# Forty fillers ahead of the L work, R squared and the root's table before it, last quarter of L before the high powers of R

## The chip, the cores and the metric

One Trainium2 chip, eight cores, each with its own engines: TensorE (PE), VectorE (DVE), ScalarE (ACT), GpSimd (POOL) and SyncE (SP), which issues the transfers here. Every core runs the same program on two of the 16 batches; nothing passes between cores. The metric is the time on the device in microseconds of the slowest core, as the median of several runs.

## The reference

```python
# _L0_gnn_ref and what is around it (B=16, N=512, D=128, 8 steps)
h = jnp.maximum(_layernorm(x, axis=-1), 0.0)           # x0
...
x0 = x                                                 # the h above
h = jnp.einsum('bnd,ed->bne', x, fc_in_w) + fc_in_b
alph = jax.nn.sigmoid(alpha_train)[:, None]
w_eff = w * jnp.clip(d, 0.0, 1.0) @ w.T
for _ in range(8):                                     # dt = 1/8
    ax = jnp.einsum('nm,bmd->bnd', adj_mx, h)
    f = alph * 0.5 * (ax - h) + h @ w_eff - h + x0
    h = h + dt * f
...
x = x + h
```

The shapes: x is (16, 512, 128), adj (512, 512), the two weight matrices (128, 128). All in fp32.

## The kernel before

Each step is linear, so the kernel writes it as h -> L h + h R + dt x0, with L (512 x 512, from adj and the gate) acting on nodes and R = dt w_eff acting on features. Since L and R act on different sides, eight steps are put together as four "giant" steps with L squared (L2T in the code) and a sum of terms: powers of R up to R^8, matrices C (sums of R's powers with binomial factors), the products q = x0 C + Z C (Z = L x0) and four rounds S <- L^2 S + q. The first S uses FR = F R^n with F the input layer's matrix.

fp32 values go through TensorE as pairs: a rounded high part (`L_hi`, made by a ScalarE copy) and a remainder (`L_lo`, a subtraction on VectorE or GpSimd); a product is three matmuls (`product`, L351 to L354). Nodes are four blocks of 128 rows; L is built and used in four quarters ("shells") as adj arrives in four transfers. The order on each engine is written out by hand, one program per engine, tied by semaphores. What matters here:

- TensorE (L487 on): 20 fillers (`warm_up`, L356: a 128 x 128 bf16 matmul of zeros into a bank that is not used yet), w_eff = the first product (L490), 6 fillers, R squared (`powers_of_r(1, ...)`, L363), 2 fillers, then quarter 0 of L transposed (`transpose_l(0)`, L389), the product for R^3 and R^4, `transpose_l(1)`, the part of L squared of quarter 0 (`l2_part`, L397 to L403), `transpose_l(2)`, `l2_part(1)`, the product for R^5 to R^8, `transpose_l(3)`, `l2_part(2)`, `fr(0)`, x0 transposed, then `l2_last` for the last quarter, which needs `LT_lo` of quarter 3.
- ScalarE (L298 on): copies R's powers out of PSUM (L244), makes part of L's first quarter (L266, once adj is there), and per quarter the two high parts `L_hi` (L257) and `LT_hi` (L259). Between quarters 1 and 2 it runs a dummy square root (L305), which loads the table of the root, then F_hi, R_hi (L249).
- GpSimd (L206 on): `L_lo` per quarter (L208), after quarter 1 `F_lo` and `R_lo` (L202), later the second `R_lo`, `Rb` (L221) and more.
- VectorE (L644 on): gate, L's quarters (`make_l`, L541 to L547), `LT_lo` (`lt_low`, L531), statistics of the layer norm (L558 to L684), four Newton operations (L688 to L694), `normalize(0)` (L564), the first nine C terms (`add_c`, L635), `lt_low(3)`, `normalize(1)`, more terms, low parts of x0, of L squared and of S, the other C terms, and `C_lo` of the odd C (L730), for which the first q product on TensorE waits.

The wait that ends in the last: `pe.wait_ge(C_odd_lo_set, 1)` (L520), after step 0, ahead of `make_q`.

Of the kernel before, what the change touches and what calls it, by code (L numbers as in the profile page):

```python
# [28 lines left out]
ACT = mybir.ActivationFunctionType  # L29
# [8 lines left out]
GIANT = STEPS // 2  # L38

WARM_UP = 20  # L40
WARM_R, WARM_R2 = 6, 2


def shell_blocks(t_count):
# [4 lines left out]
def build(nc, x_rows, adj_blocks, columns, matrices, fc_b, out):  # L49
# [6 lines left out]
    with ExitStack() as ctx:  # L56
        def sb(name, shape, dt=F32):
            return ctx.enter_context(nc.sbuf_tensor(name, shape, dt))
# [21 lines left out]
        ones, unused = sb("ones", [P, 1]), sb("unused", [P, 2])  # L80
# [155 lines left out]
        def _(act):  # L236
# [5 lines left out]
            def powers_of_r(n, lo, hi):  # L242
                act.wait_ge(R_done, n)
                nc.scalar.activation(R[:, lo:hi + 1, :], ps_tp[1][:, 0:(hi + 1 - lo) * P], ACT.Copy).then_inc(R_set, 1)  # L244

            def r_high(n):
                act.wait_ge(R_set, 3 + n)
                four = slice(1 + 4 * n, 5 + 4 * n)
                nc.scalar.activation(R_hi[:, four, :], R[:, four, :], ACT.Copy).then_inc(R_hi_set, 1)  # L249

            def fr(n):
                act.wait_ge(FR_done, n + 1)
                nc.scalar.activation(FR[:, 1 + 4 * n:5 + 4 * n, :], ps_tp[1][:], ACT.Copy).then_inc(FR_set, 1)

            def split_l(k):
                act.wait_ge(L_set if k < T - 1 else L_T_set, k + 1)
                nc.scalar.activation(L_hi[:, k], L[:, k], ACT.Copy).then_inc(L_hi_set, 1)  # L257
                act.wait_ge(LT_done, k + 1)
                nc.scalar.activation(LT_hi[:, k, :], ps_st[k % 2][:], ACT.Copy).then_inc(LT_hi_set, 1)  # L259

            def make_l0():

                act.wait_ge(shell_in[0], 16)
                act.wait_ge(gate_set, 1)
                for r in range(T - 2, T):
                    ins = nc.scalar.activation(L[:, r, 0, :], adj_sb[:, T + r - 1, :], ACT.Copy, scale=gate[:, r:r + 1])  # L266
                ins.then_inc(L_act_set, 1)
# [25 lines left out]
            def s_high(s, t):  # L293

                act.wait_ge(S_set, T * s + t + 1)
                nc.scalar.activation(S_hi[(s + 1) % 2][:, t], S[:, t], ACT.Copy).then_inc(S_hi_set, 1)  # L296

            powers_of_r(1, 1, 1)  # L298
            make_l0()
            powers_of_r(2, 2, 2)  # L300
            split_l(0)
            powers_of_r(3, 3, 4)
            split_l(1)

            nc.scalar.activation(unused[:, 1:2], ones[:], ACT.Sqrt)  # L305
            act.wait_ge(mats_in, 16)
            nc.scalar.activation(F_hi[:], fc_sb, ACT.Copy).then_inc(F_hi_set, 1)
            r_high(0)
            split_l(2)
            act.wait_ge(ln_chain, 5)  # L310
            nc.scalar.activation(std[:], var_eps[:], ACT.Sqrt).then_inc(std_set, 1)
            powers_of_r(4, 5, 8)
            r_high(1)
            split_l(3)
            fr(0)
            x0T_high(0)
            x0_high(0)
# [32 lines left out]
        def _(pe):  # L350
            def product(o, a, b, start, stop):  # L351
                nc.tensor.matmul(o, a[0], b[0], start=start, stop=False)  # L352
                nc.tensor.matmul(o, a[0], b[1], start=False, stop=False)  # L353
                return nc.tensor.matmul(o, a[1], b[0], start=False, stop=stop)  # L354

            def warm_up(count):  # L356
                for _ in range(count):
                    nc.tensor.matmul(ps_acc[T - 1][:, 0:P], warm[:], warm[:], start=True, stop=True)

            def powers_of_r(n, by, lo, hi):  # L360

                pe.wait_ge(R_set, n)
                nc.tensor.matmul(ps_tp[1][:, 0:(hi + 1 - lo) * P], R[:, by, :], R[:, lo:hi + 1, :],  # L363
                                 start=True, stop=True).then_inc(R_done, 1)

            def high_powers_of_r():

                pe.wait_ge(R_lo_set, 1)
                product(ps_tp[1][:], (R_hi[:, 4, :], R_lo[:, 4, :]), (R_hi[:, 1:5, :], R_lo[:, 1:5, :]), True,
                        True).then_inc(R_done, 1)  # L370
# [11 lines left out]
            def transpose_l(k):  # L382

                pe.wait_ge(L_T_set, k + 1)
                pe.wait_ge(L_act_set, 1)
                if k >= 2:
                    pe.wait_ge(LT_lo_set, k - 1)
                for r in range(T):
                    ins = nc.tensor.transpose(ps_st[k % 2][:, r * P:(r + 1) * P], L[:, r, k, :], ident[:])  # L389
                ins.then_inc(LT_done, 1)  # L390

            def l2_part(k):

                pe.wait_ge(LT_hi_set, k + 1)
                pe.wait_ge(L_hi_set, k + 1)
                for m in range(T):
                    nc.tensor.matmul(ps_acc[m][:], L_hi[:, k, m, :], LT_hi[:, k, :], start=(k == 0), stop=False)  # L397
                pe.wait_ge(LT_lo_set, k + 1)
                for m in range(T):
                    nc.tensor.matmul(ps_acc[m][:], L_hi[:, k, m, :], LT_lo[:, k, :], start=False, stop=False)  # L400
                pe.wait_ge(L_lo_set, k + 1)
                for m in range(T):
                    nc.tensor.matmul(ps_acc[m][:], L_lo[:, k, m, :], LT_hi[:, k, :], start=False, stop=False)  # L403
# [87 lines left out]
            pe.wait_ge(ident_set, 1)  # L491
            warm_up(WARM_R)
            powers_of_r(1, 1, 1, 1)
            warm_up(WARM_R2)
            transpose_l(0)
            powers_of_r(2, 2, 1, 2)
            transpose_l(1)
            l2_part(0)
            transpose_l(2)
            l2_part(1)  # L500
            high_powers_of_r()
            transpose_l(3)
            l2_part(2)
            fr(0)
            transpose_x0(0)
# [23 lines left out]
        def _(dve):  # L529
            def lo_part(lo, full, hi):  # L530
                return nc.vector.tensor_tensor(lo, full, hi.bitcast(F32), ALU.subtract)  # L531
# [19 lines left out]
            def lt_low(k):  # L551
                dve.wait_ge(LT_hi_set, k + 1)
                lo_part(LT_lo[:, k, :], ps_st[k % 2][:], LT_hi[:, k, :]).then_inc(LT_lo_set, 1)
# [7 lines left out]
            def normalize(b):  # L561
                for t in range(T):
                    i = b * T + t
                    ins = nc.vector.tensor_scalar(normed[:, b, t, :], xs[:, b, t, :], mean[:, i:i + 1], rstd[:, i:i + 1],  # L564
                                                  ALU.subtract, ALU.mult)
                ins.then_inc(normed_set, 1)
# [55 lines left out]
            def in_turn(*lists):  # L622
                return [term for n in range(max(map(len, lists))) for terms in lists for term in terms[n:n + 1]]
# [4 lines left out]
            def add_c(terms):  # L628

                for k, matrix, factor in terms:  # L630
                    if k in last_of_k:
                        dve.wait_ge(C_chain, last_of_k[k])
                    c_k = C[:, k % 2, GIANT - 1 - k // 2, :]
                    so_far = c_k if k in last_of_k else dt_ident[:]
                    nc.vector.scalar_tensor_tensor(c_k, matrix, factor, so_far, ALU.mult, ALU.add).then_inc(C_chain, 1)  # L635
                    added[0] += 1
                    last_of_k[k] = added[0]
# [61 lines left out]
            f_term = [c_terms(k)[-1:] for k in range(STEPS)]  # L699
            dve.wait_ge(dt_ident_set, 1)  # L700
            dve.wait_ge(R_set, 4)
            add_c(in_turn(r_terms[4], r_terms[6], r_terms[2]))
            lt_low(3)
            normalize(1)
            dve.wait_ge(FR_set, 1)
            add_c(f_term[4] + f_term[6])
# [83 lines left out]
```

## Time and profile before

| | us |
|---|---|
| median of 3 runs (77.80 to 78.72) | 78.45 |
| profiled execution, span of the slowest core (core 4) | 76.2 |
| spans of the eight cores | 74.9 to 76.2 |
| TensorE busy in core 4 | 66.1 (87%) |
| VectorE busy in core 4 | 54.6 (72%) |
| ScalarE, GpSimd busy in core 4 | 30.4, 20.3 |

The span runs from a core's first to its last instruction; the time of a run has some 2.3 us more around it. Times in rows are microseconds from the start of the span. A row of the timeline merges instructions of a kind that follow each other; "x4" is how many. PE rows are matmuls, PEld rows the loading of weights beside them. Ends of matmuls are modelled: from the start of one to the start of the next is what one costs, and a group's last one shows a tail of about 0.2 us. The granted clock is given as a share of 2.4 GHz, and 0.50 is 1.2 GHz.

### The profile page before, as it was taken

Reading aid. Unit: us, or ns where it says so; the run is one execution under the profiler, and the core shown is the slowest. Engines: PE = TensorE matmul, PEld = TensorE weight load, DVE = VectorE, ACT = ScalarE, POOL = GpSimd, SP = SyncE. Lnnn points to the kernel's source line nnn. Section 1 sums busy time; section 2 is a strip of 40 time slices with the busy share of each in tenths; the row PEclk is TensorE's granted clock in tenths of the full one; section 3 lists DMA queues with packets and bytes.
Section 4 is the critical chain, followed back from the end, with each engine's and each line's share of the span. In section 5 each row is a group of like instructions: output and inputs, shape, how many; then the busy total and the mean of one; then the engine's idle time right before and its main releaser. Section 6 shows DMA issues by size and latency. Waiting matters only on the chain.

```text
span 76.2 us, 1132 instructions; the slowest of 8 cores (74.9 to 76.2 us)
## 1 busy us (share of the span) xinstructions
PE 66.1 (87%) x399; PEld 58.4 (77%) x399; DVE 54.6 (72%) x144; ACT 30.4 (40%) x65; POOL 20.3 (27%) x36
## 2 busy tenths in 40 slices
PE   4960099999998199999999999999999999999950
PEld 4850088788885188988899978888899999999940
DVE  1400469999899998989999999958976492492440
ACT  6210469932373428998993200102202260260000
POOL 5270065592049900092004300303302000000000
PEclk9999655599999999999999999999999999999999
DMA  0968720000000000000000000000000000000052
GB/s 15 141 168 278 275 89 1 0 0 0 0 4 0 0 0 9 0 0 0 4 0 0 0 0 9 0 0 0 0 0 0 0 0 9 0 0 0 0 180 95
DMA packets 1877, 2.43 MB, mean 32 GB/s; under 512 B 208, under 2 KB 1360, under 8 KB 1872
## 3 DMA queue, kind: packets, MB, share of 16 engines
q1 hardware_dynamic: 1872, 2.36, 11.3%
q8 instruction: 3, 0.05, 0.3%
q14 instruction: 2, 0.02, 0.1%
HBM read 1.84 MB, written 0.52 MB: 31 GB/s over the span
## 4 chain that ended last, share of the span: by engine, by line
PE 76%; DMA 10%; DVE 7%; issue 2%; ACT 2%; SPq 1%; DVEq 0%
PE ps_acc L352 11%; PE ps_acc L354 11%; PE ps_acc L353 11%; DMA adj_sb<-adj_blocks 10%; PE ps_tp L352 6%; PE ps_tp L354 6%; PE ps_tp L353 6%; DVE C L635 5%; PE ps_acc L397 3%; PE ps_st L389 3%; PE ps_acc L400 3%; PE ps_st L354 3%; PE ps_st L353 3%; PE ps_st L352 3%; PE ps_acc L403 2%; PE ps_tp L434 2%
## 5 line engine op out<-in xcount | busy, mean ns | idle before, releaser
L296 ACT ACTIVATE S_hi<-S 128x256 fp32r<-128x256 f32 x12 | 5.0, 418 | 19.7 <-DVE S L610 19.7
L354 PE MATMUL ps_acc<-S_hi,L2T_lo 128*128 128x256 f32 x32 | 9.1, 284 | 0.0
L352 PE MATMUL ps_acc<-S_hi,L2T_hi 128*128 128x256 f32 x32 | 9.1, 284 | 0.0
L353 PE MATMUL ps_acc<-S_lo,L2T_hi 128*128 128x256 f32 x32 | 9.0, 282 | 0.0
L208 POOL TENSOR_TENSOR L_lo<-L,L_hi 128x512 fp32r<-128x512 f32 x4 | 5.3, 1328 | 10.1 <-ACT L_hi L257 10.1
L635 DVE SCALAR_TENSOR_TENSOR C<-R,C 128x128 f32<-128x128 f32 x21 | 7.7, 414 | 0.1
L531 DVE TENSOR_TENSOR S_lo<-S,S_hi 128x256 fp32r<-128x256 f32 (+1 forms) x14 | 7.2, 523 | 0.3 <-ACT S_hi L296 0.3
L389 PE MATMUL ps_st<-ident,L 128*128 128x128 f32 x16 | 3.3, 348 | 4.2 <-ACT L L266 4.2
L389 PEld LDWEIGHTS ps_st<-ident,L 128*128 128x128 f32 x16 | 2.6, 182 | 4.9 <-DVE L L544 4.4
L233 POOL TENSOR_TENSOR xq<-q,xs 128x256 f32<-128x256 f32 x4 | 2.9, 736 | 12.2 <-DVE q L600 12.2
L353 PEld LDWEIGHTS ps_acc<-S_lo,L2T_hi 128*128 128x128 f32 x32 | 6.1, 189 | 0.0
L352 PEld LDWEIGHTS ps_acc<-S_hi,L2T_hi 128*128 128x128 f32 x32 | 6.1, 189 | 0.0
L354 PEld LDWEIGHTS ps_acc<-S_hi,L2T_lo 128*128 128x128 f32 x32 | 6.0, 188 | 0.0
L541 DVE SCALAR_TENSOR_TENSOR L<-adj_sb,gate,diag_blocks 128x128 f32<-128x128 f32 x4 | 2.4, 601 | 4.9 <-DMA adj_sb<-adj_blocks 4.9
L352 PE MATMUL ps_tp<-S_hi,L2T_hi 128*128 128x256 f32 x16 | 4.6, 285 | 0.0
L354 PE MATMUL ps_st<-S_hi,L2T_lo 128*128 128x256 f32 x16 | 4.6, 285 | 0.0
L354 PE MATMUL ps_tp<-S_hi,L2T_lo 128*128 128x256 f32 x16 | 4.5, 284 | 0.0
L610 DVE TENSOR_TENSOR S<-ps_acc,q 128x256 f32<-128x256 f32 x6 | 2.5, 424 | 2.8 <-PE ps_acc L354 2.6
L352 PE MATMUL ps_st<-S_hi,L2T_hi 128*128 128x256 f32 x16 | 4.5, 283 | 0.0
L353 PE MATMUL ps_st<-S_lo,L2T_hi 128*128 128x256 f32 x16 | 4.5, 282 | 0.0
L353 PE MATMUL ps_tp<-S_lo,L2T_hi 128*128 128x256 f32 x16 | 4.5, 281 | 0.0
L397 PE MATMUL ps_acc<-LT_hi,L_hi 128*128 128x512 f32 x12 | 4.4, 499 | 0.0
(158 smaller groups left out, 186.2 us busy)
## 6 DMA issues: line engine op xcount, KB each, us to landing
xs<-x_rows SPq DMA_DIRECT2D x2, 256.0 KB, 7.7
out<-y SPq DMA_DIRECT2D x4, 128.0 KB, 2.0
adj_sb<-adj_blocks SPq DMA_DIRECT2D x1, 448.0 KB, 7.4
adj_sb<-adj_blocks SPq DMA_DIRECT2D x1, 320.0 KB, 7.7
adj_sb<-adj_blocks SPq DMA_DIRECT2D x1, 192.0 KB, 7.7
mats<-matrices SPq DMA_DIRECT2D x1, 128.0 KB, 7.7
cols<-columns SPq DMA_DIRECT2D x1, 67.0 KB, 1.9
adj_sb<-adj_blocks SPq DMA_DIRECT2D x1, 64.0 KB, 7.5
```

What stands on the lines that cost most here:

```text
L208: nc.gpsimd.tensor_tensor(L_lo[:, k], L[:, k], L_hi[:, k].bitcast(F32), ALU.subtract).then_inc(L_lo_set, 1)
L233: nc.gpsimd.tensor_tensor(xq[:, t], q[:, t, :, GIANT - 1, :], xs[:, :, t, :], ALU.add).then_inc(xq_set, 1)
L296: nc.scalar.activation(S_hi[(s + 1) % 2][:, t], S[:, t], ACT.Copy).then_inc(S_hi_set, 1)
L352: nc.tensor.matmul(o, a[0], b[0], start=start, stop=False)
L353: nc.tensor.matmul(o, a[0], b[1], start=False, stop=False)
L354: return nc.tensor.matmul(o, a[1], b[0], start=False, stop=stop)
L389: ins = nc.tensor.transpose(ps_st[k % 2][:, r * P:(r + 1) * P], L[:, r, k, :], ident[:])
L397: nc.tensor.matmul(ps_acc[m][:], L_hi[:, k, m, :], LT_hi[:, k, :], start=(k == 0), stop=False)
L531: return nc.vector.tensor_tensor(lo, full, hi.bitcast(F32), ALU.subtract)
L541: ins = nc.vector.scalar_tensor_tensor(L[:, s, s, :], adj_sb[:, at, :], gate[:, s:s + 1], diag_blocks[:, s, :], ALU.mult, ALU.add)
L610: nc.vector.tensor_tensor(S[:, t], step_rows(s, t), q[:, t, :, s, :], ALU.add).then_inc(S_set, 1)
L635: nc.vector.scalar_tensor_tensor(c_k, matrix, factor, so_far, ALU.mult, ALU.add).then_inc(C_chain, 1)
```

## The change

The 2 fillers ahead of quarter 0 become 40. The product for R^3 and R^4 stands ahead of them on TensorE, and ScalarE copies R squared out before it touches L. The dummy root, and with it the table load, comes ahead of R's first copy. The transposes of the last quarter come ahead of the product for R^5 to R^8; ScalarE's copies and VectorE's `lt_low(3)` for it move ahead of R^5 to R^8 and of the C terms. No work is added but 38 fillers, and none is dropped.

```diff
--- before.py
+++ after.py
@@ -38,7 +38,7 @@
 GIANT = STEPS // 2
 
 WARM_UP = 20
-WARM_R, WARM_R2 = 6, 2
+WARM_R, WARM_R2 = 6, 40
 
 
 def shell_blocks(t_count):
@@ -295,23 +295,23 @@
                 act.wait_ge(S_set, T * s + t + 1)
                 nc.scalar.activation(S_hi[(s + 1) % 2][:, t], S[:, t], ACT.Copy).then_inc(S_hi_set, 1)
 
+            nc.scalar.activation(unused[:, 1:2], ones[:], ACT.Sqrt)
             powers_of_r(1, 1, 1)
+            powers_of_r(2, 2, 2)
             make_l0()
-            powers_of_r(2, 2, 2)
             split_l(0)
             powers_of_r(3, 3, 4)
             split_l(1)
 
-            nc.scalar.activation(unused[:, 1:2], ones[:], ACT.Sqrt)
             act.wait_ge(mats_in, 16)
             nc.scalar.activation(F_hi[:], fc_sb, ACT.Copy).then_inc(F_hi_set, 1)
             r_high(0)
             split_l(2)
             act.wait_ge(ln_chain, 5)
             nc.scalar.activation(std[:], var_eps[:], ACT.Sqrt).then_inc(std_set, 1)
+            split_l(3)
             powers_of_r(4, 5, 8)
             r_high(1)
-            split_l(3)
             fr(0)
             x0T_high(0)
             x0_high(0)
@@ -491,15 +491,15 @@
             pe.wait_ge(ident_set, 1)
             warm_up(WARM_R)
             powers_of_r(1, 1, 1, 1)
+            powers_of_r(2, 2, 1, 2)
             warm_up(WARM_R2)
             transpose_l(0)
-            powers_of_r(2, 2, 1, 2)
             transpose_l(1)
             l2_part(0)
             transpose_l(2)
             l2_part(1)
+            transpose_l(3)
             high_powers_of_r()
-            transpose_l(3)
             l2_part(2)
             fr(0)
             transpose_x0(0)
@@ -699,8 +699,8 @@
             f_term = [c_terms(k)[-1:] for k in range(STEPS)]
             dve.wait_ge(dt_ident_set, 1)
             dve.wait_ge(R_set, 4)
+            lt_low(3)
             add_c(in_turn(r_terms[4], r_terms[6], r_terms[2]))
-            lt_low(3)
             normalize(1)
             dve.wait_ge(FR_set, 1)
             add_c(f_term[4] + f_term[6])
```

TensorE from the program's start, before (L358 are fillers, L490 w_eff, L363 powers of R, L389 transposes of L, L397 on the square of L):

```order
L358 MATMUL ps_acc<-warm 128x128 x20
L490 MATMUL ps_tp<-cols,wTd 128x128
L358 MATMUL ps_acc<-warm 128x128 x6
L363 MATMUL ps_tp<-R 128x128
L358 MATMUL ps_acc<-warm 128x128 x2
L389 MATMUL ps_st<-ident,L 128x128 x4
L363 MATMUL ps_tp<-R 128x256
L389 MATMUL ps_st<-ident,L 128x128 x4
L397 MATMUL ps_acc<-LT_hi,L_hi 128x512 x4
```

and now:

```order
L358 MATMUL ps_acc<-warm 128x128 x20
L490 MATMUL ps_tp<-cols,wTd 128x128
L358 MATMUL ps_acc<-warm 128x128 x6
L363 MATMUL ps_tp<-R 128x128
L363 MATMUL ps_tp<-R 128x256
L358 MATMUL ps_acc<-warm 128x128 x40
L389 MATMUL ps_st<-ident,L 128x128 x8
L397 MATMUL ps_acc<-LT_hi,L_hi 128x512 x4
```

Both small powers of R stand ahead of 40 fillers, and the transposes of quarters 0 and 1 follow each other.

ScalarE from the program's start, before (L244 copies a power of R, L266 makes blocks of L, L257 and L259 are L_hi and LT_hi):

```order
L241 ACTIVATE exp_alpha<-cols 128x4
L244 ACTIVATE R<-ps_tp 128x128
L266 ACTIVATE L<-adj_sb,gate 128x128 x2
L244 ACTIVATE R<-ps_tp 128x128
L257 ACTIVATE L_hi<-L 128x512
L259 ACTIVATE LT_hi<-ps_st 128x512
L244 ACTIVATE R<-ps_tp 128x256
L257 ACTIVATE L_hi<-L 128x512
L259 ACTIVATE LT_hi<-ps_st 128x512
L305 ACT_TABLE_LOAD
L305 ACTIVATE unused<-ones 128x1
L307 ACTIVATE F_hi<-mats 128x128
```

and now:

```order
L241 ACTIVATE exp_alpha<-cols 128x4
L298 ACT_TABLE_LOAD
L298 ACTIVATE unused<-ones 128x1
L244 ACTIVATE R<-ps_tp 128x128 x2
L266 ACTIVATE L<-adj_sb,gate 128x128 x2
L257 ACTIVATE L_hi<-L 128x512
L259 ACTIVATE LT_hi<-ps_st 128x512
L244 ACTIVATE R<-ps_tp 128x256
L257 ACTIVATE L_hi<-L 128x512
L259 ACTIVATE LT_hi<-ps_st 128x512
L307 ACTIVATE F_hi<-mats 128x128
L249 ACTIVATE R_hi<-R 128x512
```

The table load left the place between quarters 1 and 2 for the place before the first power of R, and the copy of R squared left the place between L's blocks and L_hi.

VectorE around the first C terms (L564 is `normalize`, L531 the low part of the last quarter's transpose):

```order
 L694 SCALAR_TENSOR_TENSOR rstd<-newton,rstd 128x8
 L564 TENSOR_SCALAR normed<-xs,mean,rstd 128x128 x4
+L531 TENSOR_TENSOR LT_lo<-ps_st,LT_hi 128x512
 L635 SCALAR_TENSOR_TENSOR C<-R,dt_ident 128x128 x3
 L635 SCALAR_TENSOR_TENSOR C<-R,C 128x128 x6
-L531 TENSOR_TENSOR LT_lo<-ps_st,LT_hi 128x512
 L564 TENSOR_SCALAR normed<-xs,mean,rstd 128x128 x4
 L635 SCALAR_TENSOR_TENSOR C<-FR,C 128x128 x2
```

LT_lo of the last quarter left the place behind the nine C terms for the place ahead of them. GpSimd's and SyncE's orders are the same.

## Rows read from the trace of the kernel before

**Rows 1.** The list of cores: span from first to last instruction, mean granted clock.
```profile
core 2: 75.3 us, clock 1.000
...
core 4: 76.2 us, clock 0.955
```

**Rows 2.** Chain that ended last, core 4: start us, length us, what.
```profile
26.46 0.50 PE ps_acc L352
...
44.70 0.47 PE ps_tp L352
```

**Rows 3.** Timeline of core 4 around 44 us: start us, length us, engine, line.
```profile
43.90 0.69 DVE L531 TENSOR_TENSOR C_lo<-C,C_hi 128x512 fp32r<-128x512 f32 x1
...
44.38 0.29 PE L354 MATMUL ps_st<-S_hi,L2T_lo 128*128 128x256 f32 x1
```

**Rows 4.** Busy time in a stretch of core 4: stretch, length, busy by engine, clock.
```profile
11.14:44.59 33.45, 31.44 (x170) 26.90 (x168) 32.11 (x89) 21.30 (x44) 13.46 (x12) 0.94 0.00 1
```

**Rows 5.** Timeline of core 4, VectorE: in brackets the idle time before, its end.
```profile
11.14 0.69 DVE L531 TENSOR_TENSOR LT_lo<-ps_st,LT_hi 128x512 fp32r<-128x512 f32 x1 [0.74 <-ACT LT_hi L259]
...
20.86 0.69 DVE L635 SCALAR_TENSOR_TENSOR C<-R,dt_ident 128x128 f32<-128x128 f32 x3 [0.22 <-ACT R L244]
```

**Rows 6.** Timeline of core 5, TensorE: first product of the last quarter.
```profile
25.66 0.50 PE L352 MATMUL ps_acc<-LT_hi,L_hi 128*128 128x512 f32 x1 [1.19 <-DVE LT_lo L531]
```

**Rows 7.** Timeline of core 4: VectorE and GpSimd side by side, 12 to 18 us.
```profile
12.53 1.37 DVE L541 SCALAR_TENSOR_TENSOR L<-adj_sb,gate,diag_blocks 128x128 f32<-128x128 f32 x1
...
14.42 1.63 DVE L558 BATCH_NORM_STATS2 stats<-xs 128x6 f32<-128x128 f32 x8
...
14.60 0.46 POOL L212 TENSOR_TENSOR F_lo<-mats,F_hi 128x128 fp32r<-128x128 f32 x1 [0.86 <-ACT F_hi L307]
...
15.12 1.29 POOL L202 TENSOR_TENSOR R_lo<-R,R_hi 128x512 fp32r<-128x512 f32 x1
...
16.37 1.31 POOL L208 TENSOR_TENSOR L_lo<-L,L_hi 128x512 fp32r<-128x512 f32 x1
...
16.56 1.15 DVE L678 TENSOR_SCALAR mean<-halves 128x8 f32<-128x8 f32 x1
...
17.63 0.15 DVE L679 TENSOR_TENSOR apart_sq<-apart 128x8 f32<-128x8 f32 x1
```

**Rows 8.** Timeline of core 4, VectorE: the later C terms of the first batch.
```profile
21.47 4.34 DVE L635 SCALAR_TENSOR_TENSOR C<-R,C 128x128 f32<-128x128 f32 x6
```

**Rows 9.** Timeline of core 2, TensorE: fillers, powers of R, transposes, products.
```profile
1.01 2.32 PE L358 MATMUL ps_acc<-warm 128*128 128x128 bf16 x20 [1.01 <-DVE warm L645]
...
4.99 0.74 PE L363 MATMUL ps_tp<-R 128*128 128x128 f32 x2
...
8.67 1.09 PE L389 MATMUL ps_st<-ident,L 128*128 128x128 f32 x4 [2.73 <-ACT L L266]
...
9.55 1.06 PE L363 MATMUL ps_tp<-R 128*128 128x256 f32 x2
...
12.63 1.09 PE L400 MATMUL ps_acc<-LT_lo,L_hi 128*128 128x512 f32 x4
...
14.47 0.60 PE L389 MATMUL ps_st<-ident,L 128*128 128x128 f32 x4
```

**Rows 10.** Busy time by stretch, core 4; the granted clock is the 0.50 or 1.00.
```profile
4.50:7.00 2.50, 0.64 (x7) 0.45 (x4) 0.00 (x0) 0.00 (x0) 0.81 (x3) 1.00 0.96 255
8.50:14.00 5.50, 4.62 (x15) 3.98 (x16) 4.66 (x14) 4.70 (x9) 2.71 (x2) 0.50 0.20 73
```

**Rows 11.** Timeline of core 4: first transposes of L, table load.
```profile
9.38 1.09 PE L389 MATMUL ps_st<-ident,L 128*128 128x128 f32 x4 [4.24 <-ACT L L266]
...
12.83 1.28 ACT L305 ACT_TABLE_LOAD   x1
```

**Rows 12.** Timeline of core 2: GpSimd L_lo of the last quarter, VectorE beside it.
```profile
20.41 2.10 POOL L208 TENSOR_TENSOR L_lo<-L,L_hi 128x512 fp32r<-128x512 f32 x1 [3.42 <-ACT L_hi L257]
20.47 3.45 DVE L635 SCALAR_TENSOR_TENSOR C<-R,C 128x128 f32<-128x128 f32 x6
```

## The prediction

> **What bounds the kernel now.** I read the list of cores first [rows 1]. The slowest core is core 4 with a span of 76.2 us, and core 2, with 75.3 us, serves below as a second witness. The median of the runs is 78.45 us, so some 2.3 us lie around the span. All sums are made on the span and moved to the median by that difference.
>
> Then the chain of waits of core 4 [rows 2]. It is TensorE nearly all the way, but it has a hole at 26.46 us, where TensorE waited for LT_lo, the low part of the last quarter of L transposed. That hole is what the reordering goes for. The reader should look at a later step of the same chain, 44.70 us, where TensorE begins the q products. The timeline there [rows 3] shows that step 0's last matmul began at 44.38 us, and that VectorE's C_lo ran from 43.90 to 44.59 us. The first q product follows C_lo by 0.11 us. So the q stage is gated by VectorE, not by TensorE. Behind it stand 31.6 us (76.2 less 44.6) in which nothing changes.
>
> The third view is the busy time of the stretch before it [rows 4]. From 11.14 to 44.59 us VectorE is busy for 32.11 of 33.45 us. It is one unbroken queue. Its two clear holes in the region that the change touches are 0.74 us ahead of the first LT_lo and 0.22 us ahead of the first C term [rows 5]. TensorE's hole of 2.01 us is therefore worth nothing by itself: core 5 has 1.19 us there instead [rows 6], and still starts its q products a few hundredths after its C_lo, as every core does.
>
> VectorE's queue is long partly because of GpSimd. Each time a GpSimd subtraction runs, a VectorE operation that reads SBUF stands until it is over [rows 7]: the term of L at 12.53 us takes 1.37 us where its like take 0.35, and `mean`, with 8 elements, takes 1.15 us where the next small one takes 0.15. The batch statistics beside F_lo and R_lo take 1.63 us for eight, no delay. The six C terms from 21.47 us take 4.34 us together [rows 8].
>
> **The change, part by part.**
> *Fillers.* In core 2 twenty fillers take 2.32 us [rows 9]. With a tail of about 0.2 us that is 0.107 us each, the lower clock (1.2 GHz); at the higher one (2.4 GHz) half of it, 0.053. The square of R is done at 5.73 us (4.99 + 0.74). Its copy now follows at once (0.1 + 0.28), then the product for R^3 and R^4, 0.85 us of the 1.06 its row shows before TensorE is free. So the 40 fillers start at 7.1 us. At the lower clock they take 40 x 0.107 = 4.3 us and end at 11.4; at the higher one 2.1 us, ending at 9.2. Core 2's L transposes start at 8.67 us now, so they are late either way. Which clock? Core 2 is on the lower one at 8.67 us (1.09 us for four transposes, 0.60 at 14.47) and on the higher one by 12.63 us (1.09 us for four matmuls of 512 columns), at most 4.0 us after its work resumed. Core 4 stays at 0.50 until at least 14 us [rows 10], 4.6 us and more after its work resumed at 9.38 [rows 11]. With work resuming at 6.2 us the rise comes at some 10.2 us by core 2, at 10.8 or later by core 4. At 10.2 some 29 fillers are gone and 11 are left at 0.053, an end at 10.8; by core 4 the end is 11.2 to 11.4. I take 11.0. Core 4 has the high clock from 4.5 to 7 us [rows 10]: its fillers start about a microsecond sooner, take 2.1 us, and end by 8.3, before its own 9.38. So a core with late columns and a low clock becomes the slowest: its transposes begin at 11.0 instead of core 4's 9.38. **+1.6 us** (0 if all cores have the high clock; +2.0).
>
> *Clock.* With no long pause the four first transposes run in 0.60 instead of 1.09 us. LT_hi and LT_lo of quarter 0 follow **0.5 us** sooner (0 if the rise comes later). All later clock gain lies beside the VectorE queue.
>
> *Square of R and its copy ahead of L.* The product (0.85 us) and the copy (0.25 us) leave the place where L_hi and the transposes of quarter 1 stood behind them. ScalarE gets L_hi(0) sooner, but LT_hi(0) waits for the transposes. Nothing on the path.
>
> *Root's table.* The load of 1.28 us [rows 11] moves to the pause before L arrives; it delays R's copy by about 0.1 us, which is in the 7.1 above. At its old place it held F_hi, R_hi and L_hi(2). They now run more than a microsecond earlier, and so do F_lo and R_lo(0) on GpSimd. That is not free.
>
> *Last quarter of L ahead of R's high powers.* TensorE's transposes (0.60) and ScalarE's two copies (1.2) go before the product and copy of R^5 to R^8. LT_lo(3) fills VectorE's 0.22 us hole: **-0.2 us**. TensorE gets LT_lo(3) a few microseconds earlier in VectorE's order and loses its hole, which becomes idle time later, ahead of C_lo.
>
> *GpSimd against VectorE.* Four things move. F_lo (0.46) and R_lo (1.29), now under the statistics and free, slide under the scaling of L blocks: up to +0.4 and +1.1. L_lo(2) slides from `mean` onto the statistics: -1.0. L_lo(3) and R_lo(1) move from C terms to the Newton steps and `normalize(0)`, one for one. The second half of Rb, which runs beside LT_lo(3) today, hits `normalize`: +0.9. The upper bound is +1.4. The lower one comes from core 2 [rows 12]: there GpSimd's L_lo(3) stood itself and took 2.10 us, while its six C terms took 3.45 instead of 4.34 us, so 0.9 us can go the other way. I take the middle of -0.9 and +1.4, rounded: **+0.3 us**. The Trainium skill, "SBUF — State Buffer", section "Who interferes with whom", says that whoever issues first gets the pair of ports they share for the whole instruction and the other fully blocks; by it GpSimd wins or loses each meeting once, and the term would be the upper +1.4. Core 2's row disagrees: GpSimd was held over several VectorE instructions.
>
> **Sum.** 1.6 - 0.5 - 0.2 + 0.3 = +1.2 us: a span of 77.4 us, a median of 78.45 + 1.2 = 79.65 us.
>
> **Rivals.**
> *A: no core is late.* The high clock holds wherever the fillers run, or L arrives as late as they end. Then the first term is 0 to 0.5, the sum -0.4 to +0.3 with the locks at their middle, 78.0 to 78.8 us. For it: core 4's fillers end a microsecond early. Against it: core 2 runs its first fillers at 0.107 us and its transposes at the same low clock.
> *B: faster.* Fillers in time, the transposes 0.5 us sooner, and GpSimd giving way as in core 2: -0.5 - 0.2 - 0.9 = -1.6, 76.9 us. It decides from the point where VectorE's C_lo ends over 0.8 us earlier. For it: the low clock is seen from 8.5 to 14 us in core 4, and TensorE's work there shrinks by almost 3 us. Against it: VectorE has only 0.96 us of holes to give. The Trainium skill, "TensorE: Matmul & The Clock Gate", section "Why this matters for your kernels", advises to keep TensorE free of pauses so that it stays fast; by that rule this rival is what the change should do.
> *C: fillers late and locks at their worst.* 1.6 - 0.2 - 0.5 + 1.4 = +2.3, and up to +3 if the clock rises only after the fillers (+2.0, no gain of 0.5): 80.8 to 81.5 us.
>
> **How the numbers follow.** Forecast 50%, A 20%, B 14%, C 16%. I take over 1% (0.8 us) as about what can be told from no change. The forecast, 79.65, is slower by 1.5%; nine tenths of its cases lie over 79.2. So slower 0.45 + 0.15 = 0.60; the same 0.05 from the forecast, 0.20 from A, 0.03 from the edges of B and C = 0.28; faster 0.12. The range leaves out the lower part of B and the far end of C: 77.7 to 81.2 us.
>
> **What would show it.** Fillers: in cores with low clock the 40 fillers take over 3 us and the first L transposes start after 10 us, with no wait for L ahead of them; cores on the high clock finish before 8.5 us. Clock: four transposes at 0.60 us. Bound: the first q product starts within 0.2 us of C_lo in every core, and step 0's last matmul ends well before it, by 1 us or more. TensorE: no wait of 2 us ahead of the first product of the last quarter. Locks: R_lo(0) beside the blocks of L with one VectorE operation over 1 us; `mean` at 0.15 us; operations of `normalize(0)` or Newton steps over 1 us. I would be wrong if C_lo to the end is not about 31.6 us, if the slowest core is one whose fillers ended before L came, or if C_lo is no longer what q waits for.

## The result: 2.7% slower, with the clock falling a second time

The changed kernel takes 80.43 us in the median of four runs (80.38 to 80.58). The kernel before, on the same chip, takes 78.22 us (77.8 to 78.72). The ratio is 1.0268, with a 95% interval of 1.020 to 1.034. The forecast was 79.65 us, 0.8 us too low. As a change it was +1.2 us, and +2.2 us were measured: the direction was right, and the size about half of what came.

The list of cores after the change, where [rows 1] answers to it:

```profile
core 1: 78.6 us, clock 0.957
core 2: 76.3 us, clock 0.978
...
core 4: 78.0 us, clock 1.000
```

The page of the slowest core, core 1, shows in its second part where the clock went. The 40 digits of a line are equal slices of the span, for PEclk the granted clock in tenths:

```profile
PE   4798989989972969999999999999999999999960
...
PEclk9999999999999755599999999999999999999999
```

The same two lines of the kernel before, core 4:

```profile
PE   4960099999998199999999999999999999999950
...
PEclk9999655599999999999999999999999999999999
```

The fillers did what they say. The hole of TensorE in slices 4 and 5 and the 0.50 behind it (slices 6 to 8) are gone. In their place the clock is at 0.50 in slices 15 to 17, from 26.4 to 33.3 us, in the middle of the work on the last quarter of L. The same fall stands in six of the eight cores (0 to 3, 5 and 7), not in cores 4 and 6. It is shorter in cores 0 and 2 (back up at 29.1 and 28.7 us) than in the other four (32.6 to 33.4 us).

TensorE's timeline in core 1 around that place. In brackets stands the idle time before an instruction and what ended it:

```profile
25.11 0.66 PE L417 MATMUL ps_tp<-ident,normed 128*128 128x128 f32 x4 [1.96 <-DVE normed L564]
25.71 0.50 PE L352 MATMUL ps_acc<-LT_hi,L_hi 128*128 128x512 f32 x1
26.05 0.40 PE L353 MATMUL ps_acc<-LT_lo,L_hi 128*128 128x512 f32 x1
...
26.57 0.63 PE L352 MATMUL ps_tp<-R_hi,F_hi 128*128 128x512 f32 x1
...
28.81 1.12 PE L417 MATMUL ps_st<-ident,normed 128*128 128x128 f32 x4 [0.76 <-DVE normed L564]
```

The wait of 2.01 us for LT_lo [rows 2] has become one of 1.96 us for `normed`, the output of `normalize(0)`, since VectorE does `normalize(0)` right ahead of LT_lo(3). A second wait of 0.76 us follows. The row of one matmul of 512 columns is 0.40 us long ahead of 26.5 us and 0.63 behind it. The stretches of core 1 show the two levels. Behind the length stand the busy times of TensorE's matmuls, TensorE's weight loads, VectorE, ScalarE and GpSimd, then the clock. The first row is the pause, the third the low clock:

```profile
23.00:25.00 2.00, 0.16 (x1) 0.00 (x0) 2.00 (x4) 0.60 (x1) 1.72 (x2) 1.00 0.00 0
25.00:26.40 1.40, 1.28 (x7) 1.02 (x8) 1.40 (x7) 0.59 (x2) 0.00 (x0) 1.00 0.00 0
26.50:33.20 6.70, 5.94 (x17) 4.28 (x16) 6.30 (x20) 4.17 (x9) 0.00 (x0) 0.50 0.00 0
```

What came of it is at the end of step 0, where [rows 3] answer. Core 1:

```profile
45.66 0.69 DVE L531 TENSOR_TENSOR C_lo<-C,C_hi 128x512 fp32r<-128x512 f32 x1
...
47.36 0.28 PE L354 MATMUL ps_st<-S_hi,L2T_lo 128*128 128x256 f32 x1
47.48 0.40 PE L352 MATMUL ps_tp<-C_hi,x0T_hi 128*128 128x512 f32 x1
```

Core 4, where the clock stayed up:

```profile
45.42 0.69 DVE L531 TENSOR_TENSOR C_lo<-C,C_hi 128x512 fp32r<-128x512 f32 x1
...
46.21 0.47 PE L352 MATMUL ps_tp<-C_hi,x0T_hi 128*128 128x512 f32 x1
```

In core 4 the q products still follow C_lo by 0.10 us. In core 1, C_lo has been ready for 1.13 us when TensorE gets there, and step 0 runs without a gap into the q products. There the bound is TensorE, as it is in cores 3, 5 and 7, where q starts 1.10 to 1.12 us after C_lo. In cores 0 and 2, with the shorter fall, it follows by 0.10.

VectorE is late in core 1 too. Behind the low clock it waits for a product of TensorE:

```profile
34.59 0.69 DVE L588 TENSOR_TENSOR S<-ps_tp,b_rows 128x512 f32<-128x512 f32 x1 [1.12 <-PE ps_tp L434]
```

The early part, which answers to [rows 9] and [rows 11]. Core 1 first:

```profile
7.24 3.42 PE L358 MATMUL ps_acc<-warm 128*128 128x128 bf16 x40
10.50 0.93 PE L389 MATMUL ps_st<-ident,L 128*128 128x128 f32 x7
...
11.77 0.69 DVE L531 TENSOR_TENSOR LT_lo<-ps_st,LT_hi 128x512 fp32r<-128x512 f32 x1 [1.23 <-ACT LT_hi L259]
```

Then core 2, whose fillers ran at the high clock and which waited for L:

```profile
6.12 2.40 PE L358 MATMUL ps_acc<-warm 128*128 128x128 bf16 x40
9.55 0.63 PE L389 MATMUL ps_st<-ident,L 128*128 128x128 f32 x4 [1.04 <-ACT L L266]
```

For every kernel I split the span of its slowest core (of quarter_alone, the slowest of cores 0 to 3) at three marks: the start of the first LT_lo on VectorE, the end of the second C_lo (the C_lo of [rows 3]), and the start of the first q product. The last column is the ratio to the kernel before, with its interval. All times are us from the timelines. What the column "to C_lo's end" gives is called VectorE's queue below. The ratios leave out executions in which one die was disturbed or that took over 1.5% more than the kernel's fastest: three of five for quarter_alone, whose profile has such a die in cores 4 to 7, three of ten for table_alone, four of ten for square_alone, at most one of any other version, and two to six of the kernel before's 13 to 35.

| kernel (core) | first LT_lo | to C_lo's end | to q | q to end | span | ratio |
|---|---|---|---|---|---|---|
| before (4) | 11.14 | 33.45 | 0.11 | 31.46 | 76.16 | 1 |
| changed (1) | 11.77 | 34.58 | 1.13 | 31.14 | 78.62 | 1.027 [1.020, 1.034] |
| fill40_alone (1) | 10.89 | 35.25 | 1.13 | 31.16 | 78.43 | 1.025 [1.018, 1.032] |
| fill40_hold (2) | 10.91 | 33.98 | 0.10 | 31.44 | 76.43 | 1.000 [0.996, 1.004] |
| quarter_alone (0) | 11.31 | 33.46 | 1.13 | 31.19 | 77.09 | 1.012 [1.004, 1.020] |
| quarter_hold (7) | 11.91 | 34.01 | 0.10 | 31.39 | 77.41 | 1.006 [1.002, 1.009] |
| table_alone (5) | 11.13 | 33.52 | 0.10 | 31.62 | 76.37 | 1.000 [0.996, 1.005] |
| no_fillers (2) | 11.90 | 33.69 | 1.13 | 31.19 | 77.91 | 1.018 [1.013, 1.023] |
| changed_hold (6) | 12.17 | 33.93 | 0.10 | 31.27 | 77.47 | 1.016 [1.008, 1.025] |
| changed_16_hold (3) | 11.16 | 34.09 | 0.10 | 31.40 | 76.75 | 1.007 [1.003, 1.011] |
| before_hold (2) | 10.95 | 33.85 | 0.10 | 31.26 | 76.16 | 1.000 [0.997, 1.004] |
| square_alone (4) | 11.61 | 32.80 | 0.11 | 31.46 | 75.98 | 0.993 [0.990, 0.997] |
| square_hold (5) | 12.04 | 32.83 | 0.10 | 31.40 | 76.37 | 0.996 [0.993, 1.000] |
| square_16_hold (3) | 11.73 | 33.95 | 0.10 | 31.39 | 77.17 | 1.003 [1.000, 1.006] |

The changed kernel's 78.62 - 76.16 = 2.46 us are 0.63 + 1.13 + 1.02 - 0.32. The spans are single executions, and the ratios are over two to twelve of each kernel. The first column also moves by up to 1 us with the arrival of L, which differs between executions: 12.04 us stands in square_hold, with only the two fillers of before ahead of L.

### The profile page after: what moved, and what is told of

The parts are those of the page before. It is cut to its first block, busy times and chain, and to the rows that moved or that the text cites. A ratio compares the mean times of both kernels' runs of the same rounds, so it can differ in the third digit from the quotient of the medians.

```text
span 78.6 us, 1208 instructions; the slowest of 8 cores (76.3 to 78.6 us)
## 1 busy us (share of the span) xinstructions
PE 70.9 (90%) x437; PEld 61.3 (78%) x437; DVE 55.2 (70%) x144; ACT 30.5 (39%) x65; POOL 20.0 (25%) x36
## 4 chain that ended last, share of the span: by engine, by line
PE 69%; DVE 20%; issue 3%; DMA 3%; ACT 1%; DVEq 0%
PE ps_acc L352 11%; PE ps_acc L353 11%; PE ps_acc L354 11%; PE ps_acc L358 5%; PE ps_tp L354 5%; PE ps_tp L352 5%; PE ps_tp L353 5%; DVE normed L564 4%; DMA cols<-columns 3%; PE ps_st L352 2%; PE ps_st L354 2%; PE ps_st L353 2%; PE ps_tp L363 2%; DVE LT_lo L531 2%; PE ps_tp L434 2%
## 5 line engine op out<-in xcount | busy, mean ns | idle before, releaser
L358 PE MATMUL ps_acc<-warm 128*128 128x128 bf16 x66 | 6.6, 284 | 1.0 <-DVE warm L645 1.0
L358 PEld LDWEIGHTS ps_acc<-warm 128*128 128x128 bf16 x66 | 6.2, 135 | 1.4 <-DVE warm L645 1.0
L531 DVE TENSOR_TENSOR S_lo<-S,S_hi 128x256 fp32r<-128x256 f32 (+1 forms) x14 | 7.0, 506 | 0.3
L635 DVE SCALAR_TENSOR_TENSOR C<-R,C 128x128 f32<-128x128 f32 x21 | 4.9, 284 | 0.1
L564 DVE TENSOR_SCALAR normed<-xs,mean,rstd 128x128 f32<-128x128 f32 x8 | 4.8, 663 | 0.0
L226 POOL TENSOR_TENSOR Rb_lo<-Rb,Rb_hi 128x512 fp32r<-128x512 f32 x2 | 2.5, 1278 | 8.6 <-ACT Rb_hi L326 8.6
```

Of the source, the lines that this page charges most:

```text
L226: nc.gpsimd.tensor_tensor(Rb_lo[:, odd], Rb[:, odd], Rb_hi[:, odd].bitcast(F32), ALU.subtract).then_inc(Rb_lo_set, 1)
```

## Experiments

**First set: which edit costs what.** Theory: the fillers overrun L, and the reordering makes the second fall of the clock. Rivals: the fillers alone make it, or the meetings of VectorE and GpSimd cost the time.

*fill40_alone.*

```diff
-WARM_R, WARM_R2 = 6, 2
+WARM_R, WARM_R2 = 6, 40
```

> The kernel before with 40 fillers instead of 2 ahead of the transposes of L, and nothing else. Filler theory: the fillers start about 6.1 to 6.5 us, overrun the arrival of L in the cores with the low clock, and the first transposes start near 10 to 10.5 us instead of 8.7 to 9.4; the order on VectorE and GpSimd is as before, so C_lo ends about 1 us later and the median rises by 0.8 to 1.5 us, to about 79.0 to 79.8. The granted clock does not fall to 0.50 at 25 us, since TensorE's waits at 24 us are as before. Rival (the second fall of the clock follows from the fillers themselves): the clock reads 0.50 from 25 or 26 us in most cores and the median is 80 or above.

The rival held. The median is 80.65 us, ratio 1.025, nearly the whole loss, and the clock falls in all eight cores at 24 to 27 us. The fillers are hardly late: in core 1 they end 2.14 us before L, and only in cores 2 and 4 do they run up to the first transposes, at 9.81 and 9.41 us. TensorE's timeline there:

```profile
5.05 2.40 PE L358 MATMUL ps_acc<-warm 128*128 128x128 bf16 x40
9.59 0.63 PE L389 MATMUL ps_st<-ident,L 128*128 128x128 f32 x4 [2.14 <-ACT L L266]
...
26.75 0.79 PE L352 MATMUL ps_acc<-LT_hi,L_hi 128*128 128x512 f32 x1 [4.59 <-DVE LT_lo L531]
27.34 0.63 PE L353 MATMUL ps_acc<-LT_lo,L_hi 128*128 128x512 f32 x1
```

With the high clock at L's arrival TensorE is done with its early work at 22.16 us instead of 23.60 (core 1 in both), and it waits 4.59 us for VectorE's LT_lo(3). The clock falls at 25.3 us. Now VectorE waits in its turn, for transposes made at the low clock. Its timeline:

```profile
31.32 0.69 DVE L534 SCALAR_TENSOR_TENSOR x0T_lo<-ps_st,x0T_hi 128x512 fp32r<-128x512 f32 x1 [1.59 <-ACT x0T_hi L275]
```

The page shows the clock at 0.50 from slice 14 to slice 16 of this kernel:

```profile
PEclk9999999999999555899999999999999999999999
```

*quarter_alone.* Only the three moves of the last quarter, as in the change (`split_l(3)`, `transpose_l(3)`, `lt_low(3)`); 2 fillers.

```diff
+            transpose_l(3)
             high_powers_of_r()
-            transpose_l(3)
```

> The kernel before with only the last quarter of L moved ahead of the high powers of R and the C terms, on ScalarE, TensorE and VectorE. Theory (the reordering makes the second fall of the clock): TensorE waits about 2 us for normed(0) and some 0.5 to 1 us more for normed(1), the clock reads 0.50 from about 24 to 31 us in most cores, step 0 ends over 0.5 us after C_lo in those cores, and the median is 0.5 to 1.5 us above the kernel before. Rival (the fall needs the fillers, or the later start): no fall near 25 us, q products start within 0.3 us of C_lo, and the median is within 0.4 us of the kernel before.

Ratio 1.012, over two executions. In cores 0 and 2 of the profiled one, TensorE has one pause of 2.3 and 2.2 us ahead of `transpose_x0(1)`, the clock falls at 27.6 us, and q comes 1.13 and 1.12 us after C_lo. In cores 1 and 3, with two pauses of 1.4 us instead, it stays up there and q follows by 0.10. The theory's part on the reordering held too, so there are two ways into the same fall.

*table_alone.* Only the table load on ScalarE, moved to where the change has it.

```diff
+            nc.scalar.activation(unused[:, 1:2], ones[:], ACT.Sqrt)
             powers_of_r(1, 1, 1)
...
             split_l(1)
-            nc.scalar.activation(unused[:, 1:2], ones[:], ACT.Sqrt)
```

> The kernel before with only the load of the root's table moved ahead of R's copy on ScalarE. Lock theory: F_hi, R_hi and L_hi(2) come 1.3 us sooner, F_lo and R_lo(0) of GpSimd meet the terms of L on VectorE, LT_lo(1) starts 3.5 to 4 us after LT_lo(0) instead of 2.7, `mean` falls from 1.15 to about 0.17 us, and the median is 0 to +0.8 us. Rival (free): median within 0.2 us and the distance from LT_lo(0) to C_lo unchanged within 0.2 us.

Ratio 1.000: the rival (free) held. `LT_lo(1)` came 2.69 us after `LT_lo(0)`, as before, not 3.5 to 4. `mean` did fall to 0.17 us, and LT_lo(2) came 6.3 us after LT_lo(0) instead of 7.0 (core 5, and core 4 before). VectorE gave this back in a wait of 0.97 us for R's copy ahead of the first C terms, and its queue still took 33.5 us.

*no_fillers.* The changed kernel with 2 fillers.

```diff
-WARM_R, WARM_R2 = 6, 40
+WARM_R, WARM_R2 = 6, 2
```

> The changed kernel with 2 fillers instead of 40. Filler theory: the transposes start at 8.7 to 9.5 us again, and the median falls by 0.8 to 1.5 us, to about 79.0 to 79.6; what is left above the kernel before is the lock meetings and the second fall of the clock at about 24 us, which stays. Rival (fillers cost nothing, L was late anyway): 80.2 to 80.6 us. Second rival (the fillers are the cause of the second fall too): no 0.50 near 25 us, and about 78.3 us.

Ratio 1.018, 80.1 us. All three ranges missed: the theory had 79.0 to 79.6 us, the first rival 80.2 to 80.6, the second about 78.3. The fall of the clock at 28 to 29 us stays in four cores, core 2 (the slowest) among them, and q is 1.08 to 1.13 us behind C_lo in these. So taking the fillers away gives back little, and the intervals of 1.018 and 1.027 overlap. Each of fillers and reordering is enough for the fall, and their prices do not add up.

**Second set: keep the clock up.** If the fall costs the time, fillers in the pause that brings it must give the time back, though they only add work.

```diff
+            def hold(bank, count):
+                pe.wait_ge(LT_lo_set, 3)
+                for _ in range(count):
+                    nc.tensor.matmul(bank[:, 0:P], warm[:], warm[:], start=True, stop=True)
```

The wait in it is for LT_lo of quarter 2, the last to be read from this bank.

*fill40_hold.* fill40_alone with 80 of them:

```diff
             transpose_x0(0)
+            hold(ps_st[0], 80)
             l2_last(0)
```

> The kernel before with 40 fillers ahead of L, and 80 more in the pause of 4.6 us ahead of l2_last(0), into a free bank. Theory: the clock no longer falls at 25 us; VectorE no longer waits 1.59 us for the second x0T_hi; C_lo ends near 44.6 us, q begins within 0.3 us of it, and the median falls from 80.65 to 78.4 to 79.1 us. Rival (what the 40 fillers cost is a different order of meetings of VectorE and GpSimd, not the clock): the median stays at 80.2 or above.

The theory held. The ratio goes from 1.025 to 1.000 [0.996, 1.004]: 80 matmuls whose results nobody reads take off 2 us, and the two intervals are far apart. TensorE in core 2, then the end of step 0 there:

```profile
21.98 4.63 PE L415 MATMUL ps_st<-warm 128*128 128x128 bf16 x80
26.77 0.50 PE L352 MATMUL ps_acc<-LT_hi,L_hi 128*128 128x512 f32 x1 [0.16 <-DVE LT_lo L537]
27.11 0.40 PE L353 MATMUL ps_acc<-LT_lo,L_hi 128*128 128x512 f32 x1
...
44.20 0.69 DVE L537 TENSOR_TENSOR C_lo<-C,C_hi 128x512 fp32r<-128x512 f32 x1
44.99 0.47 PE L352 MATMUL ps_tp<-C_hi,x0T_hi 128*128 128x512 f32 x1
```

A matmul takes 0.40 us instead of 0.63, VectorE's queue shrinks from 35.25 to 33.98 us, and q is back at 0.10 us behind C_lo.

*changed_hold.* The changed kernel with 36 and 10 of them.

```diff
+            hold(ps_st[0], 36)
             transpose_x0(0)
...
+            hold(ps_st[0], 10)
             transpose_x0(1)
```

> The changed kernel with two more stretches of fillers on TensorE, 36 ahead of the transposes of normed(0) and 10 ahead of those of normed(1), into a PSUM bank that is free there, where TensorE stood idle for 1.96 and 0.5 to 1.4 us. Theory (the second fall of the clock, brought by these pauses, makes TensorE and then VectorE late): no granted clock of 0.50 between 20 and 40 us, q products begin within 0.3 us of the end of C_lo in every core, and the slowest core is one whose first 40 fillers ended late: a span near 77.5 to 78.0 us and a median of 79.3 to 79.9 us instead of 80.43. Rival (the fall is beside the path, VectorE's meetings with GpSimd are the cost): the clock stays up and the median is still 80.2 to 80.7 us.

79.68 us, ratio 1.016 instead of 1.027, and q at 0.10 us in every core. The medians put the fall at about 0.8 us in the changed kernel; the two intervals overlap, and the rows carry the verdict. What remains lies elsewhere. The slowest core is core 6 (77.5 us, clock 1.000), whose fillers ended late, as expected.

*before_hold.* Control: the kernel before with 36 of them.

```diff
+            hold(ps_st[0], 36)
             l2_last(0)
```

> Control: the kernel before with 36 fillers in its pause of 2 us ahead of l2_last(0), nothing else. The clock does not fall at that place in the kernel before, so by the clock theory this changes nothing: within 0.3 us of the kernel before. If the fillers' load itself costs or gives time (power, later start of the products), it shows here: 0.5 us or more.

Ratio 1.000 [0.997, 1.004], as the clock theory has it. Fillers in this pause cost nothing that could be measured, and bring nothing where the clock did not fall.

*square_alone.* Only the square of R ahead of L, on TensorE (shown) and ScalarE.

```diff
             powers_of_r(1, 1, 1, 1)
+            powers_of_r(2, 2, 1, 2)
             warm_up(WARM_R2)
             transpose_l(0)
-            powers_of_r(2, 2, 1, 2)
```

> The kernel before with only the product and the copy of R squared moved ahead of the transposes and the copies of L; 2 fillers. Theory (beside the path): within 0.4 us of the kernel before. Rival (ScalarE's copies of L and with them GpSimd's L_lo(1) come at another time and meet VectorE's terms of L): the start of LT_lo(1) moves from 2.7 to about 4 us after that of LT_lo(0), and up to 1 us of it is left at C_lo: +0.5 to +1 us. The two single edits together (quarter 1.2%, table 0) left 0.6% of the changed kernel without fillers unexplained; this run shows whether it is this edit.

Ratio 0.993, with an interval that ends at 0.997, but this is over six executions of 77.65 to 78.09 us. The other four took 78.85 to 79.25 us. Over all ten the median is 78.04 us, where the kernel before has 78.32, and the mean is 78.36 us against 78.35 (without one execution of 85.7). So a gain is not shown. `LT_lo(1)` still starts 2.7 us after `LT_lo(0)`, and VectorE's queue is 32.8 us in seven cores, where the kernel before has 33.0 in five and 33.4 to 33.6 in three. The rival missed.

**Third set: what is left of the loss, and a better version.**

*changed_16_hold.* changed_hold with 16 fillers ahead of L.

```diff
-WARM_R, WARM_R2 = 6, 40
+WARM_R, WARM_R2 = 6, 16
```

> As the changed kernel with the fillers in its later pauses, but with 16 instead of 40 fillers ahead of L. Theory (what is left of the loss is, half and half, fillers that overrun L's arrival in the cores with the low clock and a VectorE queue that is 1 us longer): the first LT_lo starts at 11.6 us or earlier in every core instead of up to 12.17, the distance from it to the end of C_lo stays at 33.9 to 34.1 us, and the median is 78.8 to 79.3 us. Rival (L's arrival sets the start, late fillers cost nothing): 79.6 us again.

Ratio 1.007 instead of 1.016, 79.08 us: the theory held. TensorE in core 3, the slowest: the 16 fillers end before L comes, and the first LT_lo starts at 11.16 us.

```profile
7.29 1.91 PE L358 MATMUL ps_acc<-warm 128*128 128x128 bf16 x16
9.87 0.63 PE L389 MATMUL ps_st<-ident,L 128*128 128x128 f32 x4 [0.67 <-ACT L L266]
```

VectorE's queue stays at 33.9 to 34.2 us in seven cores. As the intervals of these two overlap, the 0.7 us between them is an estimate.

*quarter_hold.* quarter_alone with the same two holds as changed_hold.

> The kernel before with the last quarter of L moved forward and fillers in the pauses ahead of the transposes of normed(0) (36) and normed(1) (10). Alone the move gave 1.012, with five cores whose q products came 1.1 us after C_lo. Theory (the loss is the fall of the clock): q 0.1 us after C_lo in every core, distance from the first LT_lo to the end of C_lo 33.4 to 33.7 us, ratio 1.000 to 1.004. Rival (the move lengthens VectorE's queue by itself): ratio 1.008 or above with no fall of the clock.

Ratio 1.006, between the two expectations. The fall is gone, and q is at 0.10 us in seven cores and 0.28 in the other. VectorE's queue is 33.6 to 34.0 us, where I had written 33.4 to 33.7. By the ratios about half of the reordering's loss (1.2%) is the clock, and the rest goes with VectorE's longer queue. The two intervals overlap, so this split is an estimate.

*square_hold and square_16_hold.* square_alone with `hold(ps_st[0], 36)` ahead of `l2_last(0)`. The second of them also has:

```diff
-WARM_R, WARM_R2 = 6, 2
+WARM_R, WARM_R2 = 6, 16
...
-            hold(ps_st[0], 36)
+            hold(ps_st[0], 60)
             l2_last(0)
```

> The kernel before with the square of R ahead of L's work and 36 fillers in TensorE's pause ahead of l2_last(0). Alone the square gave 0.9934. Two of its eight cores had a fall of the clock at 25 us and q products 1 us after C_lo. Theory: with the fall gone q begins 0.1 us after C_lo in every core; the slowest core was not one of the two, so the ratio stays at 0.990 to 0.995. Rival (the gain of the square alone was chance): 0.998 to 1.002.

> The kernel before with the square of R ahead of L, 16 fillers behind it and 60 in the pause ahead of l2_last(0). The 16 fillers end by about 8.5 us, before L in nearly every core, so that the clock is up when L arrives and its first transposes take 0.60 instead of 1.09 us. Theory: the first LT_lo comes 0.4 us sooner after L's arrival, the pause ahead of l2_last(0) grows but is filled; if VectorE's distance to C_lo stays at 32.8 us the ratio is 0.986 to 0.990; rival, if it grows to 33.9 us as it did with 40 fillers alone (GpSimd's work comes at other times): 0.998 to 1.003.

square_hold is at 0.996 [0.993, 1.000], between the two expectations. q follows C_lo by 0.10 us in every core. The medians of all executions give 0.996 for square_alone too, so by the medians moving the square is worth about 0.4%, and neither version is clearly faster than the kernel before. square_16_hold is at 1.003: the rival held. The two differ in VectorE's queue, 32.8 us in seven cores against 33.95. Combining the square with a higher clock did not help.

The traces show what goes with the shorter queue. In the cores where it is 33.0 us or less in the kernel before (five), before_hold (four), square_alone and square_hold (seven each), GpSimd's `L_lo` of the last quarter took 1.5 to 2.6 us, as in [rows 12]: there GpSimd stood. In every core of the changed kernel and of the kernels with 40 fillers it took 1.3 to 1.4 us, and the queue was 33.9 us or more.

## Why the prediction came out as it did

**Bound: the step that failed.** The prediction said that q is gated by VectorE alone, that "all later clock gain lies beside the VectorE queue", and that step 0 would end 1 us or more ahead of C_lo. Its own rows spoke against it: in [rows 3] step 0's last matmul began at 44.38 us and C_lo ended at 44.59. TensorE was not far ahead of VectorE but level with it, with some 0.2 us of slack. The stretch that [rows 4] averages hides this. From 29 us on, TensorE (the first busy time) has no gap in the kernel before, and VectorE (the third) has some:

```profile
29.00:44.60 15.60, 15.60 (x100) 13.95 (x98) 14.82 (x42) 11.66 (x26) 3.96 (x3) 1.00 0.00 1
```

A TensorE that becomes later by 1 us is the bound at once, and in cores 1, 3, 5 and 7 of the changed kernel it was. Two signs that the prediction named for being wrong came true there: q no longer waits for C_lo, and C_lo to the end is 32.3 us in core 1 instead of 31.6. Even in core 4, where the clock stayed up, step 0's last matmul began only 0.3 us ahead of the end of C_lo (45.82 and 46.11 us), not 1 us or more.

**Clock: only half followed.** The first transposes gained what was said. Four took 0.63 us in core 2 (forecast 0.60), and fill40_alone's first LT_lo starts 2.1 us after VectorE's first term of L (8.81 to 10.89 us in core 1), where the kernel before needs 2.5 (8.61 to 11.14 in core 4). What was missing is that the clock can fall again. The prediction let TensorE's hole "become idle time later" and priced it at nothing. fill40_hold and changed_hold show the price: about 2 us in the kernel with the fillers alone, about 0.8 in the changed one, by two routes. VectorE's queue gets longer because VectorE waits for products at the low clock (35.25 against 33.98 us; 34.58 in core 1 against 33.95 in core 4 of the changed kernel), and q waits for step 0 (1.0 us). The Trainium skill, "TensorE: Matmul & The Clock Gate", section "HAM oscillation — how this bites in real kernels", describes such a pattern, in which waits between bursts let TensorE fall back and the next burst starts slow. The trace agrees in part: the fall comes behind a wait of 1.96 us, but the burst starts at 0.40 us a matmul and only goes to 0.63 at 26.5 us, 1.4 us later. The section of the Trainium skill that rival B rested on asks for no long pauses between bursts of matmuls. The change closed one pause, at 6 to 9 us, where the low clock lay beside VectorE's queue, and left the later one open, where it did not.

**Fillers: right in place, priced a little too high.** Predicted was +1.6 for late fillers and -0.5 for the transposes, so LT_lo(0) 1.1 us later. Measured was +0.63 in core 1 and +1.01 in core 4 (12.15). Fillers of 3.1 to 4.1 us in the six cores with the low clock, 2.40 in cores 2 and 5, and first transposes at 10.06 to 10.88 us in those six are as forecast. Core 4 itself was expected on the high clock and ran at the low one.

**Last quarter: -0.2 us was not seen.** The move alone, with the clock kept up (quarter_hold), has a queue of 33.6 to 34.0 us, where the kernel before has 33.0 to 33.6. GpSimd's `L_lo` of the last quarter took 1.3 us in all its cores, where it had stood in five cores before, which points to VectorE paying for one meeting more.

**Locks: +0.3 forecast, 0.5 measured in core 4 and 1.0 in core 6.** Core 4's queue went from 33.45 to 33.95 us and core 6's from 32.98 to 33.95, both without the second fall. The meetings in core 4, beside which [rows 7] and [rows 8] stand:

```profile
13.00 1.40 POOL L208 TENSOR_TENSOR L_lo<-L,L_hi 128x512 fp32r<-128x512 f32 x1 [2.62 <-ACT L_hi L257]
13.16 1.32 DVE L544 TENSOR_SCALAR L<-adj_sb,gate 128x128 f32<-128x128 f32 x1
...
14.82 1.39 DVE L541 SCALAR_TENSOR_TENSOR L<-adj_sb,gate,diag_blocks 128x128 f32<-128x128 f32 x1
...
18.70 0.17 DVE L678 TENSOR_SCALAR mean<-halves 128x8 f32<-128x8 f32 x1
...
20.28 1.22 DVE L692 SCALAR_TENSOR_TENSOR newton<-newton,rstd 128x8 f32<-128x8 f32 x1
...
21.74 3.72 DVE L564 TENSOR_SCALAR normed<-xs,mean,rstd 128x128 f32<-128x128 f32 x4
```

`mean` is free, R_lo(0) meets a block of L, and a Newton step and `normalize(0)` pay for L_lo(3), R_lo(1) and Rb, each as the prediction listed. Their undisturbed lengths elsewhere in the traces are 0.28, 0.35, 0.17 and, for four, 1.12 us, so these four rows lose 5.7 us. In the kernel before, 1.37, 1.15 and 4.34 us against 0.35, 0.15 and 1.54 lose 4.8 us. That is about one meeting more; part of it went into holes of VectorE such as that of [rows 5], and 0.5 us is left at C_lo. The forecast let GpSimd give way in part, as in [rows 12]; in the changed kernel its `L_lo` of the last quarter took 1.3 us in every core, and it did not. That each GpSimd subtraction holds up VectorE, as the prediction puts it, is too broad: the statistics of [rows 7] run beside two of them without delay, and in [rows 12] GpSimd stands. By the rule of the Trainium skill, "SBUF — State Buffer", section "Who interferes with whom", the term was to be at its upper +1.4; the measured 0.5 and 1.0 us lie between that and the forecast.

**The sum** came into its range with luck. In core 1, LT_lo(0) came 0.5 us earlier than forecast, and the clock's second fall, which had no term, added more than that: the queue and the wait for step 0 grew by 2.15 us, where the forecast had 0.1. Without the second fall the changed kernel takes 79.68 us (changed_hold), which is what was forecast, but there too the queue grew by 0.5 us and not by 0.1, and the part behind q was 0.2 us shorter. Four slips are in the working: rival A's terms add up to -0.4 to +0.1, not +0.3; rival C's far end is +3.2, not +3; TensorE's 4.62 busy us in [rows 10] would shrink by 2.3 at the high clock, not by almost 3; and q starts 0.10 us after C_lo in every core of the kernel before, not a few hundredths.

What stays open: cores 4 and 6 of the changed kernel had pauses of 1.95 us too and kept their clock, and table_alone's core 2 lost it after 2.03 us while its other cores did not. A pause of 2 us makes the fall possible and does not decide it. Nor is it shown what decides whether GpSimd or VectorE stands for the last `L_lo`.

## What to carry to other kernels

Where TensorE and another engine run level, price the edit on both. Look at when TensorE's last instruction before the join begins, not only at which engine the join waits for, and take the busy times of the last stretch before the join, not those of the whole. Work that keeps the clock up early makes TensorE arrive early at its next wait, and the clock may fall there, where it hurts more. Put fillers into that wait: 36 of them cost nothing that could be measured here. When two edits each lead to the same loss, undoing one of them shows little, so run each of them alone.

## What the runs showed of the hardware

- With the high clock at L's first transposes (0.61 to 0.63 us for four instead of mostly 1.09) the whole kernel became 2.5% slower (fill40_alone), and 80 more useless matmuls took that back (fill40_hold).
- Fillers in a pause added no measurable delay: before_hold has 36 of them and a ratio of 1.000 [0.997, 1.004].
- An earlier TensorE can lengthen VectorE's queue without adding a wait: 32.8 us in square_hold and 33.95 in square_16_hold, with idle times of VectorE of 1.1 and 1.2 us in them. In the first, GpSimd's last `L_lo` takes 2.31 us (core 5), in the second 1.36 (core 3), and one more VectorE operation takes over 1 us. `mean`, a VectorE operation of 8 elements a partition, takes 1.15 us beside a GpSimd subtraction and 0.17 alone.
